# A fused graph-attention and attention kernel: POOL adds five blocks of exponentials a head in place of three, and PE makes two sums a head

## The chip, the cores and the metric

The kernel runs on one core of a Trainium2 chip. The metric is the device time of one execution in microseconds (us), as a median over runs. Engines are named as in the profile: PE multiplies matrices (PEld is its weight load), DVE and POOL work elementwise, ACT evaluates functions, SP issues the DMAs. In the source they are `tensor`, `vector`, `gpsimd`, `scalar` and `sync`.

## What is computed

Sixteen batches of 512 tokens with 128 features pass through a graph attention layer and then through a block of four attention heads with four "experts" each. The change lies in the second part. Cut to what matters, for batch b, head n, expert e and rows s, t:

```python
scores = einsum('bnesd,bntd->bnest', q, k) * d**0.5 + causal
att = softmax(scores, axis=-1)
qkv = einsum('bnest,bntd->bnesd', att, v)
gs = softmax(einsum('bnsf,nef->bnse', out, gate_w) + gate_b, axis=-1)
mixed = einsum('bnsed,bnse->bnsd', out, gs)
hn = layernorm(mixed + resid, ln_g, ln_b)
```

After that come a small two-layer network with a second layernorm, a softmax gate over the heads, and a residual addition.

## The kernel before

**Two phases.** `phase_gnn` computes the graph layer and takes about the first 235 us. `phase_ffn` does the rest and is the one that the change touches.

**Steps and units.** `phase_ffn` runs 18 batch turns (`FIRST` to `LAST`) of four head steps, n = 0 to 3, of 11 units each, u = 0 to 10. Every engine walks through the same steps and units in its own written order, and semaphores tie the engines together. In step n of batch turn bt several heads are at work at once: the current head gets its row maxima (pass 1); the head before it (`begun`) has its first five score blocks exponentiated in units 6 to 10; the head two back (`ending`) has its last five in units 0 to 4. The tail of batch bt-1 (`t1`: gate softmax, mixing, first layernorm) and of batch bt-2 (`t2`: the small network, second layernorm, output) is threaded between them at fixed units.

**Pass 1.** PE multiplies one score tile into one of two banks `b_p1` (L1202); DVE reduces it to row maxima (L921, or L926 for two or four experts at once); PE may run two units ahead of DVE. At a step's end DVE negates the maxima (`negate`, L933 and L935). In unit 1 of the next step PE transposes them (L1267), ACT copies them to `mrow`, and a DMA brings them beside the queries.

**Pass 2.** The causal scores of a head are computed again, transposed, as ten blocks (j, i) with i >= j of 128 keys by 128 queries for all four experts: blocks 0 to 3 have j = 0, blocks 4 to 6 have j = 1, 7 and 8 have j = 2, block 9 has j = 3. PE makes a block (L1219, with L1222 for the diagonal), ACT exponentiates it (L1180) into `prob_0` (j = 0) or `prob_j`.

**Products and sums.** `values(h, j)` multiplies the exponentials of key block j by V into `b_out` (L1239). `sums(h, j)` multiplies them by a matrix of ones into `b_sum` (L1252), which gives the softmax denominators. Before the change POOL adds blocks 4 to 6 to blocks 1 to 3 of `prob_0` (`add`, L875) once `values(h, 0)` has read them. PE then makes three sums: j = 3 (128 columns an expert), j = 2 (256), and j = 0 (512), which holds j = 1 as well. In a step, `values` 1 and 2 stand in unit 4, `values` 3 and the sums 3 and 2 in unit 6, sum 0 in unit 8, and `values(begun, 0)` in unit 10.

**The gate chain of `t1`.** In step 2: PE adds the gate products to `b_sum` (L1305, unit 0), ACT copies the bank to `SG` (L1139, unit 1), PE transposes it (L1334, unit 6), DVE turns it into logits (`weights_1`, L944 and L947, unit 7; `weights_2`, L955 to L963, unit 8), ACT takes the exponential (`gexp`, L1142, unit 9), DVE normalises it (`weights_3`, L970 and L972, unit 10; `weights_4`, L979 and L982, in unit 0 of step 3). In step 3, for each of four row tiles: PE transposes the heads (`natural`, L1340), DVE multiplies by the weights (`weigh`, L990, units 1, 3, 5, 7), POOL adds the experts and the residual in three operations (`mix`, L850, L855, L857, units 2, 4, 6, 8). DVE then sums the rows (`mean`, L998, unit 9), centres them (L1003) in unit 1 of the next step 0, forms the variance (L1008, L1010) in unit 2, POOL raises it to the power -1/2 (`power`, L861, unit 3 of step 0), and DVE multiplies by it (L1014, unit 6), after which PE transposes the result (L1311, through the helper at L1190).

Of the kernel before, what the change touches and what calls it, by code (L numbers as in the profile page):

```python
# [14 lines left out]
T = N // P  # L15
# [5 lines left out]
UNITS2 = 10  # L21
ADDS = T - 1
SUMS = T - 1
# [666 lines left out]
def phase_ffn(nc, t, k, sig, stack):  # L690
# [100 lines left out]
    with nc.Block() as block:  # L791
# [51 lines left out]
        def _(pool):  # L843
# [26 lines left out]
            def add(h, v):  # L870

                pool.wait_ge(S["p2_exp"], h.g * UNITS2 + v + 1)
                pool.wait_ge(S["values"], h.g * T + 1)
                to = prob_0[:, h.n % 2, unit_pass2(v)[1]]
                nc.gpsimd.tensor_tensor(to, to, prob_j[:, v - T], ALU.add).then_inc(S["added"], 1)  # L875

            def body(bt):
                t1, t2 = bt.shift(-1), bt.shift(-2)
                for n in range(NH):
                    ending = Head(bt, n - 2)  # L880
                    for u in range(UNITS):
# [21 lines left out]
                        if n == 3 and t1.real() and u in (2, 4, 6, 8):  # L903
                            mix(t1, u // 2 - 1)
# [4 lines left out]
        def _(dve):  # L909
# [125 lines left out]
            def between(bt, n, u):  # L1035
# [7 lines left out]
                if u == (7, 8, 9, 8)[n] and ending.real():  # L1043
                    dve.wait_ge(S["values"], (ending.g + 1) * T)
                    dve.wait_ge(live_in, (ending.bt.num + 1) * 16 * NE)
                    nc.vector.tensor_tensor(OT[:, ending.bt.par, ending.n], b_out[:], live[:, ending.n],  # L1046
                                            ALU.mult).then_inc(S["OT"], 1)
# [36 lines left out]
                if n == 2 and t1.real():  # L1084
                    if u == 7:
                        weights_1(t1)
                    if u == 8:
                        weights_2(t1)
                    if u == 10:
                        weights_3(t1)  # L1090
                if n == 3 and t1.real():
                    if u == 0:
                        weights_4(t1)
                    if u in (1, 3, 5, 7):
                        weigh(t1, u // 2)
                    if u == 9:
                        mean(mixed_h, sum_a, S["mixed"], (t1.num + 1) * T, S["ln_a"], t1)
# [19 lines left out]
        def _(act):  # L1117
            def between(bt, n, u):
# [17 lines left out]
                if n == 2 and t1.real():  # L1136
                    if u == 1:
                        act.wait_ge(S["gate_mm"], t1.num + 1)
                        nc.scalar.activation(SG[:], b_sum[:], ACT.Copy).then_inc(S["SG"], 1)  # L1139
                    if u == 9:  # L1140
                        act.wait_ge(S["w_chain"], (t1.num + 1) * 5)
                        nc.scalar.activation(gexp[:], logit[:], ACT.Exp).then_inc(S["gexp"], 1)  # L1142
# [44 lines left out]
        def _(pe):  # L1187
# [69 lines left out]
            def between(bt, n, u):  # L1257
                _, begun, ending, nxt, ahead = heads(bt, n)
                t1, t2, nx = bt.shift(-1), bt.shift(-2), bt.shift(1)
# [29 lines left out]
                if ending.real():  # L1289
                    if u == 4:  # L1290
                        values(ending, 1)
                        values(ending, 2)
                    if u == 6:
                        values(ending, 3)
                        sums(ending, 3)
                        sums(ending, 2)
                    if u == 8:
                        sums(ending, 0)
                if u == 10 and begun.real():
                    values(begun, 0)  # L1300
                if n == 2 and u == 0 and t1.real():
# [5 lines left out]
                    ins.then_inc(S["gate_mm"], 1)  # L1307
                if n == 0 and t2.real():
# [22 lines left out]
                if n == 2 and t1.real() and u == 6:  # L1331
# [11 lines left out]
                if n == 2 and t1.real() and u == 10:  # L1343
                    natural(0)
                if n == 3 and t1.real() and u in (2, 4, 6):
                    natural(u // 2)
# [56 lines left out]
```

## Time and profile before

| | |
|---|---|
| time, median of 3 runs | 1269.15 us (1265.04 to 1270.59) |
| profiled execution: time, span | 1270.78 us, 1269.0 us |
| mean granted PE clock, share of full speed | 0.946 |
| PE, PEld, DVE busy | 1114.5, 610.9, 974.3 us |
| ACT, POOL busy | 643.4, 692.6 us |
| L875, the additions on POOL | 192 of 128x512, 254.6 us |

The span runs from the first to the last instruction of the profiled execution. A busy share is an average over both phases and the ends. PE's busy time counts matmuls that overlap in its pipeline, so a busy PE need not be at its peak. Times in the rows below are microseconds from the start of the span.

### The profile page before, as it was taken

To read this page: it belongs to the slowest core of one execution; us is meant where nothing else is said; L and a number is where in the kernel's file an instruction comes from. 1 tells how busy PE (TensorE), PEld (TensorE's weight loads), DVE (VectorE), ACT (ScalarE), POOL (GpSimd) and SP (SyncE) were. 2 spreads that over 40 slices of the span, in tenths; PEclk is the share of its full clock that TensorE was granted. 3 is DMA by queue.
4 is the path that set the end of the run, shared out by engine and by line. 5 is a ranking of instruction groups with operands and counts; after the bars stand their busy time and mean duration, and the time that the engine had idled before them with its cause. 6 is when DMAs were issued, how large, how long until landed. Compare 5 with 4: busy or idle time off the path is not lost.

```text
span 1269.0 us, 22192 instructions
## 1 busy us (share of the span) xinstructions
PE 1114.5 (88%) x7590; PEld 610.9 (48%) x7590; DVE 974.3 (77%) x2573; ACT 643.4 (51%) x1249; POOL 692.6 (55%) x615
## 2 busy tenths in 40 slices
PE   3887888699899999999999999999999999999842
PEld 2554555354545555454545454545454545455421
DVE  4898996567788787878887878887888888887542
ACT  2886886145454555445544555454545454545410
POOL 3576775023455555656565655646564655555653
PEclk8898999589999999999999999999999999999965
DMA  5332340676373746364646465655555464644000
GB/s 149 125 125 84 125 108 1 94 100 93 53 101 62 102 66 94 60 94 59 94 61 94 68 92 77 92 76 83 77 83 78 76 92 61 96 68 57 11 9 8
DMA packets 74528, 99.74 MB, mean 79 GB/s; under 512 B 8240, under 2 KB 35280, under 8 KB 74416
## 3 DMA queue, kind: packets, MB, share of 16 engines
q1 hardware_dynamic: 74416, 98.32, 47.4%
q8 instruction: 61, 1.00, 0.4%
q14 instruction: 51, 0.42, 0.1%
HBM read 21.36 MB, written 4.19 MB: 20 GB/s over the span
## 4 chain that ended last, share of the span: by engine, by line
PE 52%; DVE 22%; DMA 10%; POOL 6%; issue 5%; SPq 2%; ACT 2%; POOLq 0%; DVEq 0%; ACTq 0%
PE b_p L1202 10%; PE b_out L1239 9%; PE b_p L1219 7%; PE b_sum L1252 6%; DVE b_p L921 6%; DMA QS_high<-q 4%; DMA QS_low<-mrow 4%; PE b_tail L1340 3%; PE b_p L1222 3%; PE b_hp L590 2%; PE b_tail L1190 2%; POOL rstd L301 2%; PE b_p L1207 2%; DVE fx L1003 2%; DVE s_row_max L926 1%
## 5 line engine op out<-in xcount | busy, mean ns | idle before, releaser
L921 DVE CUSTOM_DVE_ANT_0 b_p<-b_p,causal 128x512 f32<-128x512 f32 (+1 forms) x512 | 316.5, 634 | 127.2 <-PE b_p L1202 126.9
L875 POOL TENSOR_TENSOR s_prob<-s_prob,s_prob_j 128x512 f32<-128x512 f32 x192 | 254.6, 1349 | 212.5 <-PE b_out L1239 206.9
L1180 ACT ACTIVATE s_prob_j<-b_p 128x512 f32<-128x512 f32 x384 | 219.9, 595 | 166.6 <-PE b_p L1219 111.8
L1180 ACT ACTIVATE s_prob<-b_p 128x512 f32<-128x512 f32 x256 | 152.6, 597 | 246.2 <-PE b_p L1219 146.5
L1202 PE MATMUL b_p<-KS,QS_low 96*128 96x256 f32 (+3 forms) x512 | 176.1, 402 | 21.5 <-DVE s_row_max L921 17.3
L1202 PE MATMUL b_p<-KS,QS_high 96*128 96x256 f32 (+3 forms) x512 | 157.6, 364 | 0.8
L926 DVE TENSOR_REDUCE s_row_max<-b_p 128x2 f32<-128x512 f32 (+1 forms) x192 | 131.9, 687 | 33.6 <-PE b_p L1207 32.6
L1202 PEld LDWEIGHTS b_p<-KS,QS_low 96*128 96x128 f32 x512 | 90.4, 197 | 134.4 <-DVE s_row_max L921 51.6
L1219 PE MATMUL b_p<-QS_low,KS 98*128 98x512 f32 x320 | 141.5, 442 | 7.8 <-DMA QS_low<-mrow 7.8
L1219 PE MATMUL b_p<-QS_high,KS 98*128 98x512 f32 x320 | 142.7, 447 | 2.0 <-ACT s_prob_j L1180 1.4
L1202 PEld LDWEIGHTS b_p<-KS,QS_high 96*128 96x128 f32 x512 | 88.6, 191 | 81.4 <-DVE s_row_max L926 26.0
L1239 PE MATMUL b_out<-s_prob_j,V 128*32 128x384 f32 (+2 forms) x1536 | 113.2, 398 | 0.0
L861 POOL TENSOR_TENSOR rstd_b<-var_b,neg_half 128x16 f32<-128x16 f32 x16 | 46.6, 2911 | 108.0 <-DVE var_b L1010 108.0
L1222 PE MATMUL b_p<-causalT,ident_bf 128*128 128x512 bf16 x256 | 102.0, 398 | 0.0
L301 POOL TENSOR_TENSOR rstd<-var_eps,neg_half 128x8 f32<-128x8 f32 (+1 forms) x20 | 42.7, 2133 | 77.2 <-DVE var_eps L350 77.2
L890 POOL TENSOR_TENSOR h<-h,pmT 128x512 f32<-128x512 f32 x16 | 18.7, 1168 | 98.6 <-ACT h L1153 98.6
L1239 PE MATMUL b_out<-s_prob,V 128*32 128x512 f32 x512 | 69.1, 611 | 3.2 <-DVE OT L1046 1.6
L921 DVE DVE_READ_ACCUMULATOR2_ANT s_row_max<- 128x1 f32 x512 | 71.6, 140 | 0.0
L1219 PEld LDWEIGHTS b_p<-QS_high,KS 98*128 98x128 f32 x320 | 61.8, 194 | 16.1 <-ACT s_prob_j L1180 8.9
L1219 PEld LDWEIGHTS b_p<-QS_low,KS 98*128 98x128 f32 x320 | 63.2, 197 | 12.2 <-issue 10.1
L590 PE MATMUL b_hp<-probT,hs 128*128 128x512 f32 x128 | 65.6, 622 | 3.6 <-DVE probT L371 3.6
L1252 PE MATMUL b_sum<-s_prob,ones_n 128*32 128x512 f32 x512 | 68.2, 604 | 0.0
(170 smaller groups left out, 2091.1 us busy)
## 6 DMA issues: line engine op xcount, KB each, us to landing
QS_low<-q SPq DMA_DIRECT2D x96, 256.0 KB, 5.6
QS_high<-q SPq DMA_DIRECT2D x96, 256.0 KB, 6.7
adj<-in_adj SPq DMA_DIRECT2D x16, 1024.0 KB, 5.4
KS<-s SPq DMA_DIRECT2D x48, 256.0 KB, 5.6
live<-live SPq DMA_DIRECT2D x64, 128.0 KB, 8.7
x_all<-in_x SPq DMA_DIRECT2D x16, 256.0 KB, 5.7
out<-fo SPq DMA_DIRECT2D x16, 256.0 KB, 5.1
QS_low<-mrow SPq DMA_DIRECT2D x32, 16.0 KB
```

What stands on the lines that cost most here:

```text
L301: nc.gpsimd.tensor_tensor(both(rstd, a, c), both(var_eps, a, c), k["neg_half"][:, 0:T * (a + c)].rearrange("p (k t) -> p k t", t=T), ALU.p ...
L590: return nc.tensor.matmul(b_hp[:], hs[:, g.par, m, 0:F], probT[:, m], start=(m == 0), stop=(m == T - 1))
L861: nc.gpsimd.tensor_tensor(out[:], var[:], k["neg_half"][:], ALU.pow).then_inc(out_sem, 1)
L875: nc.gpsimd.tensor_tensor(to, to, prob_j[:, v - T], ALU.add).then_inc(S["added"], 1)
L921: nc.vector.tensor_tensor_reduce(out=src, in0=src, in1=k["causal"][:, N - width:N], scale=1.0, scalar=-3e38, op0=ALU.add, op1=ALU.max, acc ...
L926: nc.vector.tensor_reduce(row_max[:, h.n % 2, es[0]:es[0] + len(es), tile], src, AX.X, ALU.max).then_inc(S["p1_reduced"], 1)
L1180: nc.scalar.activation(prob(h, v).rearrange("p e q -> p (e q)"), b_p2[:, v % 2], ACT.Exp, scale=SCALE).then_inc(S["p2_exp"], 1)
L1202: ins = nc.tensor.matmul(bank[:, i], QS[h.n // 2][0:KROWS, h.n % 2, e, P * tile:P * tile + P], KS[0:KROWS, h.bt.par, h.n, 0:width], start= ...
L1219: ins = nc.tensor.matmul(bank, KS[:, h.bt.par, h.n, P * j:P * j + P], QS[h.n // 2][:, h.n % 2, :, P * i:P * i + P], start=True, stop=(i > ...
L1222: ins = nc.tensor.matmul(bank, k["ident_bf"][:], bcast(k["causalT"][:], 1, NE), start=False, stop=True, skip_group_check=True)
L1239: ins = nc.tensor.matmul(b_out[D * e:D * e + D, P * j:N].rearrange("p (i q) -> p i q", q=P), V[:, h.bt.par, j, D * h.n:D * h.n + D], prob_ ...
L1252: ins = nc.tensor.matmul(b_sum[D * e:D * e + D, P * j:N].rearrange("p (i q) -> p i q", q=P), k["ones_n"][:, h.n], prob_of(h, j, e), start= ...
```

## The change

`ADDS` goes from 3 to 5 and `SUMS` from 3 to 2. POOL now also adds blocks 7 and 8 (j = 2) to blocks 2 and 3 of `prob_0`, one addition in each of units 0 to 4, and each of the two new ones waits for the addition into the same block before it. PE drops `sums(h, 2)`. The collected `sums(h, 0)` goes from unit 8 of the step in which the head ends to unit 4 of the following step (`late`), and `values` 3 with sum 3 from unit 6 to unit 7.

Since the last head's sum now comes later, the gate chain of `t1` is moved: the gate products to unit 4 of step 2, the copy to `SG` to unit 5, its transposition to unit 8, `weights_1` and `weights_2` to units 9 and 10, `gexp` to unit 0 of step 3, `weights_3` and `weights_4` to units 1 and 2, `natural` to units 1, 4, 6, 8, `weigh` to units 3, 5, 7, 9, `mix` to units 4, 6, 8, 10, and `mean` to unit 10. The masked copy of `b_out` (`OT`, L1046) goes from unit 7 to 8 in step 0.

```diff
-ADDS = T - 1
-SUMS = T - 1
+ADDS = 5
+SUMS = 2
...
                 pool.wait_ge(S["values"], h.g * T + 1)
-                to = prob_0[:, h.n % 2, unit_pass2(v)[1]]
+                j, i = unit_pass2(v)
+                if j > 1:
+                    pool.wait_ge(S["added"], h.g * ADDS + [unit_pass2(w) for w in range(T, UNITS2)].index((j - 1, i)) + 1)
+                to = prob_0[:, h.n % 2, i]
...
-                        if n == 3 and t1.real() and u in (2, 4, 6, 8):
-                            mix(t1, u // 2 - 1)
+                        if n == 3 and t1.real() and u in (4, 6, 8, 10):
+                            mix(t1, u // 2 - 2)
...
-                if u == (7, 8, 9, 8)[n] and ending.real():
+                if u == (8, 8, 9, 8)[n] and ending.real():
...
-                    if u == 7:
+                    if u == 9:
                         weights_1(t1)
-                    if u == 8:
+                    if u == 10:
                         weights_2(t1)
+                if n == 3 and t1.real():
+                    if u == 1:
+                        weights_3(t1)
+                    if u == 2:
+                        weights_4(t1)
+                    if u in (3, 5, 7, 9):
+                        weigh(t1, u // 2 - 1)
                     if u == 10:
-                        weights_3(t1)
-                if n == 3 and t1.real():
-                    if u == 0:
-                        weights_4(t1)
-                    if u in (1, 3, 5, 7):
-                        weigh(t1, u // 2)
-                    if u == 9:
                         mean(mixed_h, sum_a, S["mixed"], (t1.num + 1) * T, S["ln_a"], t1)
...
                 if n == 2 and t1.real():
-                    if u == 1:
+                    if u == 5:
                         act.wait_ge(S["gate_mm"], t1.num + 1)
...
-                    if u == 9:
+                if n == 3 and t1.real():
+                    if u == 0:
                         act.wait_ge(S["w_chain"], (t1.num + 1) * 5)
...
+                late = Head(bt, n - 3)
...
-                    if u == 6:
-                        values(ending, 3)
-                        sums(ending, 3)
-                        sums(ending, 2)
-                    if u == 8:
-                        sums(ending, 0)
-                if u == 10 and begun.real():
-                    values(begun, 0)
-                if n == 2 and u == 0 and t1.real():
+                if u == 4 and late.real():
+                    sums(late, 0)
+                if n == 2 and u == 4 and t1.real():
...
+                if u == 7 and ending.real():
+                    values(ending, 3)
+                    sums(ending, 3)
+                if u == 10 and begun.real():
+                    values(begun, 0)
...
-                if n == 2 and t1.real() and u == 6:
+                if n == 2 and t1.real() and u == 8:
                     pe.wait_ge(S["SG"], t1.num + 1)
...
-                if n == 2 and t1.real() and u == 10:
-                    natural(0)
-                if n == 3 and t1.real() and u in (2, 4, 6):
-                    natural(u // 2)
+                if n == 3 and t1.real() and u in (1, 4, 6, 8):
+                    natural(u // 2 - (u > 1))
```

## Rows read from the trace of the kernel before

**Rows 1.** The page, part 1: busy time, share of the span, instructions.

```profile
PE 1114.5 (88%) x7590; PEld 610.9 (48%) x7590; DVE 974.3 (77%) x2573; ACT 643.4 (51%) x1249; POOL 692.6 (55%) x615
```

**Rows 2.** PE in order of time, one batch: start, length, engine, line, [wait before].

```profile
754.36 0.27 PE L1267 MATMUL b_prep<-ident,minus_max 128*32 128x128 f32 x1
...
756.22 0.66 PE L1340 MATMUL b_tail<-ident,OT 128*128 128x128 f32 x4 [0.58 <-DVE wo L990]
...
761.02 0.83 PE L1252 MATMUL b_sum<-s_prob_j,ones_n 128*32 128x128 f32 x16
...
763.37 1.07 PE L1252 MATMUL b_sum<-s_prob,ones_n 128*32 128x512 f32 x8
...
768.30 0.28 PE L1267 MATMUL b_prep<-ident,minus_max 128*32 128x128 f32 x1
...
771.30 0.44 PE L1202 MATMUL b_p<-KS,QS_low 96*128 96x384 f32 x1 [1.03 <-DVE s_row_max L921]
...
784.00 0.28 PE L1267 MATMUL b_prep<-ident,minus_max 128*32 128x128 f32 x1 [0.41 <-DVE minus_max L935]
...
798.20 0.27 PE L1267 MATMUL b_prep<-ident,minus_max 128*32 128x128 f32 x1
...
814.20 0.27 PE L1267 MATMUL b_prep<-ident,minus_max 128*32 128x128 f32 x1
```

**Rows 3.** Stretches: length, busy PE, PEld, DVE, ACT, POOL, granted clock, DMA share, GB/s.

```profile
754.36:768.30 13.94, 13.31 (x104) 7.39 (x103) 12.43 (x32) 6.38 (x13) 10.29 (x16) 1.00 0.52 79
798.20:814.20 16.00, 15.46 (x120) 9.32 (x119) 12.33 (x36) 8.15 (x17) 8.91 (x8) 1.00 0.67 95
...
826.00:887.00 61.00, 57.68 (x420) 30.83 (x420) 49.09 (x126) 29.86 (x57) 34.14 (x30) 0.97 0.54 78
```

**Rows 4.** PE in order of time: one product group in two batches.

```profile
650.83 2.36 PE L1239 MATMUL b_out<-s_prob_j,V 128*32 128x384 f32 x16
...
772.45 1.28 PE L1239 MATMUL b_out<-s_prob_j,V 128*32 128x384 f32 x16
```

**Rows 5.** DVE in order of time, the same batch as rows 2.

```profile
763.17 0.68 DVE L990 TENSOR_TENSOR wo<-b_tail,weight 128x512 f32<-128x512 f32 x1
...
765.76 0.69 DVE L998 TENSOR_REDUCE sum_a<-mixed 128x16 f32<-128x512 f32 x1
...
769.06 1.52 DVE L1003 SCALAR_TENSOR_TENSOR fx<-sum_a,mixed 128x512 f32<-128x512 f32 x1
...
775.71 0.69 DVE L1014 TENSOR_TENSOR fx<-fx,rstd_a 128x512 f32<-128x512 f32 x1
...
782.73 1.22 DVE L935 SCALAR_TENSOR_TENSOR minus_max<-s_row_max,minus_max 128x16 fp32r<-128x16 f32 x1
...
796.06 0.17 DVE L935 SCALAR_TENSOR_TENSOR minus_max<-s_row_max,minus_max 128x16 fp32r<-128x16 f32 x1
...
809.70 0.22 DVE L957 TENSOR_TENSOR logit<-logit,gate_b 128x64 f32<-128x64 f32 x1
...
812.71 0.17 DVE L935 SCALAR_TENSOR_TENSOR minus_max<-s_row_max,minus_max 128x16 fp32r<-128x16 f32 x1
```

**Rows 6.** POOL in order of time, the same batch.

```profile
765.27 0.45 POOL L857 TENSOR_TENSOR mixed<-mixed,resid 128x128 f32<-128x128 f32 x1
...
782.63 3.75 POOL L875 TENSOR_TENSOR s_prob<-s_prob,s_prob_j 128x512 f32<-128x512 f32 x3 [0.30 <-PE b_out L1239]
...
795.31 2.91 POOL L861 TENSOR_TENSOR rstd_b<-var_b,neg_half 128x16 f32<-128x16 f32 x1 [7.17 <-DVE var_b L1010]
...
813.02 1.28 POOL L875 TENSOR_TENSOR s_prob<-s_prob,s_prob_j 128x512 f32<-128x512 f32 x1 [6.46 <-PE b_out L1239]
```

**Rows 7.** Groups by line and shape, 300 to 1250 us: busy, mean ns, idle.

```profile
L1252 PE MATMUL b_sum<-s_prob_j,ones_n 128*32 128x256 f32 x488 | 38.9, 392 | 0.0
```

**Rows 8.** PE in order of time, the tail after the last head.

```profile
1211.69 1.06 PE L1305 MATMUL b_sum<-OT,gate 128*32 128x512 f32 x8 [0.24 <-DVE OT L1046]
...
1216.40 1.01 PE L1190 MATMUL b_tail<-ident,fo 128*128 128x128 f32 x4 [3.64 <-DVE fo L1079]
```

## The prediction

> **What bounds the kernel now.** I read the page's busy times first [rows 1]. PE leads with 88%, DVE follows with 77%; POOL has room (55%). An average doesn't tell whether PE has slack, so I went to one batch in the middle and read PE in order of time [rows 2]. The transposition of the row maxima, L1267, stands once in each head step, so its starts cut the batch into four intervals, which I name by the step in which they begin: interval 3 from 754.36 to 768.30 (13.94 us), interval 0 to 784.00 (15.70), interval 1 to 798.20 (14.20), interval 2 to 814.20 (16.00), 59.84 in all. The three longest waits of PE there are 0.58 for `weigh`, 1.03 for a row maximum and 0.41 for the negated maxima. So PE sets the pace, but DVE is close behind: busy 12.43 of 13.94 us in interval 3 [rows 3]. Work taken from PE is a gain only as far as DVE can follow. Each of the three waits ends with a DVE operation.
>
> Two more things are to be seen. First, the granted clock. In 5 of the 14 stretches of 61 us between 338 and 1192 us its mean is 0.97, one of them shown [rows 3]; there PE ran at 1.2 GHz in place of 2.4 for some us, after an idle of about 1 us like that at 771.30, and one group of products took 2.36 us in place of 1.28 [rows 4]. Second, DVE against POOL. The negation L935 takes 0.17 us [rows 5], but 1.22 at 782.73, where an addition of L875 had begun at 782.63 [rows 5, 6]: it ended at 783.95, when the first of three additions of 1.25 us was over. L1003 takes 1.52 at 769.06 while POOL adds, L1014 with as many elements 0.69 at 775.71, with no addition running [rows 5]. What these have in common is two operands in SBUF on DVE while POOL runs an addition. I call this the collision.
>
> The Trainium skill (SBUF — State Buffer, Who interferes with whom) states it as a lock: a DVE operation with two SBUF inputs and a POOL operation that reads SBUF exclude each other for the whole instruction. By that rule the negation at 796.06 would have waited for the power operation that ran from 795.31 to 798.22, some 2 us; the row shows 0.17 [rows 5, 6], so here the rule holds for the additions and not for that operation. Priced by the rule, the moved operations would meet the power operation too; I charge them for the additions alone.
>
> **Removed from PE.** `sums(h, 2)`, 8 matmuls a head. The group of sums 3 and 2 took 0.83 us [rows 2], of which 256 of 384 columns are sum 2: 0.55 us. The bounds are 0.39, one of its matmuls [rows 7], and 0.64, the group's busy time over the 61 heads it holds [rows 7]. Four intervals a batch save 2.2 us, and all 64 heads 35 us if PE alone counted.
>
> **Moved on PE.** Sum 0 (1.07 us [rows 2]) stays within its interval, from unit 8 to unit 4. The gate products (about 1.0, L1305 [rows 8]) go from unit 0 to unit 4 of step 2, so out of interval 1 into interval 2. One group of `natural` goes from interval 2 to interval 3 (0.66 as reported [rows 2], taken at 0.4 because neighbours overlap in the pipeline). ACT's copy to `SG` now stands in unit 5, where it has no exponential; its wait for the gate products costs nothing as long as PE's unit 4 is over 2 us of products without new scores. `gexp` on ACT in unit 0 of step 3 has the exponentials of blocks 6 to 9 queued behind it, and POOL's additions behind those.
>
> **Added on POOL.** Two additions a head at 1.25 us [rows 6], 160 us in all. POOL ends each step's additions before the sum that needs them (unit 4 of the next step), so PE does not wait for them. Behind them queue L894 in step 1 (PE needs it in unit 5, which sum 0 in unit 4 delays by about as much as one addition), L866 to L902 in step 2 (not needed before unit 6 of step 3) and `mix` in step 3 (not needed before `weigh` has run twice more): nothing for these. Their cost is the power operation behind them in step 0 and what they collide with. The wait for the addition into the same block is free: that one is at least two additions back in order, or one for block 8.
>
> **Interval 1** is bound by PE; DVE had idle time there. 14.20 - 0.55 - 1.0 = 12.6.
>
> **Interval 2** is where the chain `weights_1`, `weights_2` meets the end of the step. On PE: 16.00 + 1.0 (gate) - 0.55 - 0.4 (`natural`) - 0.35 (of the 0.54 that PE idles there [rows 3]) = 15.7. Before, the negation ended at 812.88 and the transposition followed at 814.20 [rows 2, 5]: a margin of 1.32. From unit 6 on PE now comes 2.3 us earlier (1.0 for sum 0, 0.55, 0.4, 0.35). DVE gets its last scores some 2.0 us earlier with it, but behind the last `OT` it has `weights_1` and `weights_2` to do (six operations of 0.2 to 0.6 us, 2.2 by my estimate) where only `weights_3` stood (0.45), so its negation ends a mere 0.2 earlier. The margin of 1.32 becomes a wait of 0.8. To that comes the collision. `values(begun, 0)` ends, and POOL's addition starts some 0.2 us later, as at 813.02 [rows 6]; before, the negation was over 0.14 us ahead of it. Now the two short two-operand operations of `weights_2`, L957 (0.22 us [rows 5]) and L963, come about 0.6 us into the first and 0.25 us into the second addition, and wait 0.65 and 1.0. Nothing (if they slip between the additions) and 3.0 (if the negation meets a third) are the bounds; I take 1.65, because the third addition waits for an exponential behind `gexp`. 15.7 + 0.8 + 1.65 = 18.15.
>
> **Interval 3** becomes DVE's. Its 12.43 busy [rows 3] plus `weights_3` (two short operations like L957 [rows 5], 0.45) plus a new wait. Before, `mean` started at 765.76, right when `mix` ended at 765.72 [rows 5, 6], one unit after the last `weigh` (763.17 to about 763.8); from `weigh` to the end of `mix` are 1.95 us. Now only one reduction of 0.6 lies between the last `weigh` and `mean`, so DVE stands for 1.35 us in each batch, with the negation behind it: 14.2. Then collisions: `weights_4` (L979 and L982) now comes in unit 2, in the middle of five additions, and the negation after `mean` meets the first addition of the next head, which starts when `mix` ends. Bounds 0 and 2.75; I take 1.4, one of the two in `weights_4` and half of the last. 15.6. The 0.58 wait of `natural` goes, but PE isn't the bound here.
>
> **Interval 0.** The power operation (2.91 us, as [rows 6]) stands behind four additions in place of three, and the fifth follows it at once. L1014, which started at 775.71 with POOL idle [rows 5], waits for the power operation and so comes just behind the start of that addition: + 1.05 before PE can transpose its result. Sum 0 no longer stands after that point (- 1.0), and half of the final 0.41 is covered: 15.70 + 1.05 - 1.0 - 0.2 = 15.5. Bounds 14.55 (no collision, sum 2 and 0.6 of the 1.03 saved) and 16.2 (L1003 collides for longer).
>
> **Sum.** 12.6 + 18.15 + 15.6 + 15.5 = 61.85 against 59.84, + 2.0 a batch. 15 batches run beside scores: + 30. The waits of PE before the clock fell were about 1 us; the new ones are as long, so I leave the falls as frequent as they are. In the tail PE has no other work: the gate products stood at 1211.69, ahead of the wait for L1190 at 1216.40 [rows 8], and now come behind it with the last sum, 2.1 us at full clock, on the path to the last gate: + 2 (0 to 4). In all + 32: 1270.78 + 32 = 1303 for a profiled execution like this one, and 1301 from the median of 1269.15.
>
> **Rival 1, not slower: the additions miss the moved operations.** If PE's `values(begun, 0)` ends over 1.2 us later against DVE than I work out, `weights_2` and the negation are through before the first addition, as they were before. Then the intervals are 12.6, 16.5, 14.2 and 14.55, 57.85 in all: - 2.0 a batch, - 30 + 2, 1241. For it speaks that L957 shows no waiting before (0.22 us [rows 5], one row of 16 alike); against it, that it stood in unit 8, where POOL has no additions, and that the margin of 0.14 us between 812.88 and 813.02 leaves nothing to give.
>
> **Rival 2: the clock.** Waits of 2 us and more in interval 2 could drop the clock in every batch. A fall costs the 1.08 us that one group lost [rows 4] and about as much on what runs beside it, 2.0 by my estimate; nine or ten more of them give + 19, 1320. With all collisions at their upper bounds besides, the intervals are 12.6, 19.5, 17.0 and 16.2: + 5.4 a batch, near 1350. For it speaks that waits of 1.03 already did it in a third of the batches; against it, that behind these waits PE has little to do until unit 4.
>
> **Rival 3: half of the collisions.** The gains of PE and the wait for `mix` nearly cancel: 1262 to 1285.
>
> **How the numbers follow.** Forecast (1285 to 1315) 0.43, rival 1 (1235 to 1262) 0.25, rival 2 (over 1315) 0.17, rival 3 0.15. The likeliest gives 1301. The range 1240 to 1330 leaves out some 0.1 on either side. This kernel's measurement can tell about 0.5% (6.3 us) from no change. Faster by more: rival 1, 0.25. Within: the lower half of rival 3, 0.09. Slower: 0.66.
>
> **What would show it.** Right: `mean` (L998) waits over 1 us for L857 in most batches; L957, L963, L979, L982 or L1014 have means well over 0.22 and 0.69; PE waits for L935 at L1267 in steps 3 and 0; L1252 without its 256-column group and PE's busy time some 30 us lower; DVE's busy share up. Wrong: those operations keep their lengths and the intervals shrink by 0.5 each; or PE waits at L1252 for POOL, which I cost at nothing.

## The result and the profile after

The changed kernel takes **1375.72 us** (median of 4 runs, 1373.21 to 1376.73) where the kernel before takes 1269.87: ratio 1.0848, 95% interval 1.0825 to 1.0871, slower by 106 us. I had forecast 1301 and at most 1330. The profiled execution of after took 1375.16 us, with a span of 1373.4.

The page, part 1 (busy time, share of the span, instructions), against [rows 1]:

```profile
PE 1146.3 (83%) x7078; PEld 629.5 (46%) x7078; DVE 1018.5 (74%) x2573; ACT 646.3 (47%) x1249; POOL 843.8 (61%) x743
```

PE has 512 matmuls fewer and is busy 32 us *longer*. That can't be work; it is the clock, as the stretches below show.

The loss repeats in every batch, so I measured all four intervals in twelve of them: from start to start of the transposition of the row maxima in PE's order of time (L1267 before, L1272 after), from the 9th to the 57th head.

| us, mean of 12 | interval 1 | interval 2 | interval 3 | interval 0 | batch |
|---|---|---|---|---|---|
| before | 14.20 | 16.60 | 13.94 | 16.08 | 60.82 |
| predicted change | -1.6 | +2.15 | +1.66 | -0.2 | +2.0 |
| after | 12.63 | 20.49 | 17.74 | 17.09 | 67.95 |
| measured change | -1.57 | +3.89 | +3.80 | +1.01 | +7.13 |

From the first transposition to the last (63 intervals) after needs 1047.4 us in place of 943.6, +103.8; from the last one to the end 80.2 in place of 77.7, +2.5. So the batches are the whole story.

PE in order of time, one batch of after (start, length, engine, line, [wait before]), against [rows 2]:

```profile
714.62 0.27 PE L1272 MATMUL b_prep<-ident,minus_max 128*32 128x128 f32 x1
...
718.06 0.66 PE L1194 MATMUL b_tail<-ident,fo 128*128 128x128 f32 x4 [1.39 <-DVE fo L1082]
...
719.62 2.36 PE L1243 MATMUL b_out<-s_prob_j,V 128*32 128x384 f32 x16
...
735.25 0.28 PE L1272 MATMUL b_prep<-ident,minus_max 128*32 128x128 f32 x1 [1.95 <-DVE minus_max L938]
...
753.09 0.28 PE L1272 MATMUL b_prep<-ident,minus_max 128*32 128x128 f32 x1 [2.27 <-DVE minus_max L938]
...
757.83 2.36 PE L1243 MATMUL b_out<-s_prob_j,V 128*32 128x384 f32 x16
...
770.28 0.28 PE L1272 MATMUL b_prep<-ident,minus_max 128*32 128x128 f32 x1 [0.40 <-DVE minus_max L938]
```

There are three long waits in a batch. Each is for DVE: one for the product into `fo`, two for the negation. Both product groups run at half speed (2.36 us in place of the 1.28 of [rows 4]).

DVE in order of time, the same batch, against [rows 5]:

```profile
716.25 1.75 DVE L1082 TENSOR_TENSOR fo<-wo,rstd_b 128x512 f32<-128x512 f32 x1 [0.66 <-POOL rstd_b L861]
...
733.02 0.67 DVE L960 TENSOR_TENSOR logit<-logit,gate_b 128x64 f32<-128x64 f32 x1
...
733.97 0.93 DVE L966 TENSOR_TENSOR logit<-logit,lmax 128x64 f32<-128x64 f32 x1
...
737.41 0.22 DVE L982 TENSOR_TENSOR gexp<-gexp,ginv 128x64 f32<-128x64 f32 x1
...
750.59 0.69 DVE L1001 TENSOR_REDUCE sum_a<-mixed 128x16 f32<-128x512 f32 x1 [1.32 <-POOL mixed L857]
...
751.19 0.62 DVE L936 TENSOR_SCALAR minus_max<-s_row_max 128x16 fp32r<-128x16 f32 x1
...
751.85 1.19 DVE L938 SCALAR_TENSOR_TENSOR minus_max<-s_row_max,minus_max 128x16 fp32r<-128x16 f32 x1
...
763.20 0.69 DVE L1017 TENSOR_TENSOR fx<-fx,rstd_a 128x512 f32<-128x512 f32 x1
```

POOL in order of time, the same batch, against [rows 6]:

```profile
713.31 2.91 POOL L861 TENSOR_TENSOR rstd_b<-var_b,neg_half 128x16 f32<-128x16 f32 x1 [4.98 <-DVE var_b L1013]
716.18 5.41 POOL L878 TENSOR_TENSOR s_prob<-s_prob,s_prob_j 128x512 f32<-128x512 f32 x4
...
732.32 2.50 POOL L878 TENSOR_TENSOR s_prob<-s_prob,s_prob_j 128x512 f32<-128x512 f32 x2 [4.42 <-PE b_out L1243]
...
750.51 3.71 POOL L878 TENSOR_TENSOR s_prob<-s_prob,s_prob_j 128x512 f32<-128x512 f32 x3
```

Read together, DVE has operations inside POOL's additions just before each wait of PE ends: L1082 (1.75 us) behind 716.18, L960 and L966 (0.67 and 0.93 in place of 0.22 each) behind 732.32 and the negation after them, L936 and L938 (0.62 and 1.19 in place of 0.17 each) behind 750.51, the last two after the 1.32 us that `mean` waits for `mix`. Operations that fall outside the additions in this batch keep their lengths: L982 (0.22), L1017 (0.69).

Stretches of after (length, busy PE, PEld, DVE, ACT, POOL, granted clock, DMA share, GB/s), against [rows 3]; the first three lie behind the three waits, the last is the twelve batches:

```profile
719.00:722.00 3.00, 3.00 (x23) 1.11 (x26) 1.53 (x5) 1.75 (x3) 3.00 (x4) 0.58 0.90 131
...
735.25:738.60 3.35, 3.35 (x13) 2.47 (x13) 3.28 (x13) 1.74 (x5) 2.00 (x2) 0.69 0.04 10
...
753.09:756.50 3.41, 3.03 (x7) 1.95 (x8) 3.35 (x9) 1.84 (x5) 1.49 (x2) 0.57 0.02 5
...
361.05:1176.50 815.45, 721.78 (x4704) 389.09 (x4705) 634.01 (x1513) 367.89 (x697) 527.94 (x469) 0.90 0.50 72
```

The same twelve batches of before, in the same view:

```profile
359.47:1089.34 729.87, 693.70 (x5089) 370.80 (x5089) 600.16 (x1513) 365.37 (x697) 415.57 (x373) 0.99 0.56 80
```

Since the engine has only two levels, a mean of 0.99 is 2% of the time at half clock, some 15 us of 730; a mean of 0.90 is 20%, some 160 us of 815. Behind each wait PE, out of work for 1.4 to 2.3 us, is back at 1.2 GHz: behind the first two in eleven of the twelve batches, behind the third in all. Read in slices of 0.5 us, the clock falls 5 times in the twelve batches of before and 34 times in those of after.

### The profile page after: what moved, and what is told of

Same layout as the page of the kernel before. It is cut to its first block, busy times and chain, and to the rows that moved or that the text cites. A ratio compares the mean times of both kernels' runs of the same rounds, so it can differ in the third digit from the quotient of the medians.

```text
span 1373.4 us, 21424 instructions
## 1 busy us (share of the span) xinstructions
PE 1146.3 (83%) x7078; PEld 629.5 (46%) x7078; DVE 1018.5 (74%) x2573; ACT 646.3 (47%) x1249; POOL 843.8 (61%) x743
## 4 chain that ended last, share of the span: by engine, by line
PE 46%; DVE 27%; POOL 8%; issue 8%; DMA 2%; ACT 1%; SPq 0%; POOLq 0%; DVEq 0%; ACTq 0%
PE b_p L1206 9%; PE b_out L1243 9%; PE b_p L1223 6%; DVE b_p L924 5%; PE b_sum L1256 5%; POOL rstd_b L861 3%; PE b_p L1226 3%; DVE s_row_max L929 3%; PE b_tail L1194 2%; DVE OT L1049 2%; DVE fo L1082 2%; DVE wo L993 2%; DVE minus_max L938 1%; PE b_hp L590 1%; PE b_tail L1344 1%
## 5 line engine op out<-in xcount | busy, mean ns | idle before, releaser
L878 POOL TENSOR_TENSOR s_prob<-s_prob,s_prob_j 128x512 f32<-128x512 f32 x320 | 408.2, 1295 | 188.9 <-PE b_out L1243 131.7
L1206 PE MATMUL b_p<-KS,QS_low 96*128 96x256 f32 (+3 forms) x512 | 188.3, 426 | 14.6 <-DVE s_row_max L924 8.3
L1206 PE MATMUL b_p<-KS,QS_high 96*128 96x256 f32 (+3 forms) x512 | 171.7, 392 | 2.3 <-DVE s_row_max L924 0.7
L1223 PE MATMUL b_p<-QS_high,KS 98*128 98x512 f32 x320 | 151.0, 475 | 0.7 <-ACT s_prob_j L1184 0.7
L1243 PE MATMUL b_out<-s_prob_j,V 128*32 128x384 f32 (+2 forms) x1536 | 140.3, 477 | 0.0
L1226 PE MATMUL b_p<-causalT,ident_bf 128*128 128x512 bf16 x256 | 116.0, 453 | 0.0
L1243 PEld LDWEIGHTS b_out<-s_prob_j,V 128*32 128x32 f32 x1536 | 42.1, 124 | 80.6 <-issue 70.8
L1256 PE MATMUL b_sum<-s_prob,ones_n 128*32 128x512 f32 x512 | 76.7, 677 | 0.0
L1272 PE MATMUL b_prep<-ident,minus_max 128*32 128x128 f32 x64 | 18.4, 288 | 69.5 <-DVE minus_max L938 69.5
L850 POOL TENSOR_TENSOR half_sum<-wo 128x256 f32<-128x256 f32 x64 | 47.1, 736 | 40.5 <-DVE wo L993 40.3
```

The costliest lines, as they stand in the source:

```text
L850: ch.step(nc.gpsimd.tensor_tensor(half_sum[:], w[:, :, 0:2], w[:, :, 2:4], ALU.add))
L1206: ins = nc.tensor.matmul(bank[:, i], QS[h.n // 2][0:KROWS, h.n % 2, e, P * tile:P * tile + P], KS[0:KROWS, h.bt.par, h.n, 0:width], start= ...
L1223: ins = nc.tensor.matmul(bank, KS[:, h.bt.par, h.n, P * j:P * j + P], QS[h.n // 2][:, h.n % 2, :, P * i:P * i + P], start=True, stop=(i > ...
L1226: ins = nc.tensor.matmul(bank, k["ident_bf"][:], bcast(k["causalT"][:], 1, NE), start=False, stop=True, skip_group_check=True)
L1243: ins = nc.tensor.matmul(b_out[D * e:D * e + D, P * j:N].rearrange("p (i q) -> p i q", q=P), V[:, h.bt.par, j, D * h.n:D * h.n + D], prob_ ...
L1256: ins = nc.tensor.matmul(b_sum[D * e:D * e + D, P * j:N].rearrange("p (i q) -> p i q", q=P), k["ones_n"][:, h.n], prob_of(h, j, e), start= ...
```

## The experiments

All times stand beside the kernel before run in the same series (medians 1266 to 1270 us). The granted clock is that of the twelve batches. The experiments are told in the order of the questions.

| kernel | us | ratio, 95% interval | int. 1 | int. 2 | int. 3 | int. 0 | batch | clock |
|---|---|---|---|---|---|---|---|---|
| before | 1269.87 | | 14.20 | 16.60 | 13.94 | 16.08 | 60.82 | 0.99 |
| after | 1375.72 | 1.0848 (1.0825 to 1.0871) | 12.63 | 20.49 | 17.74 | 17.09 | 67.95 | 0.90 |
| e1 | 1318.58 | 1.0413 (1.0389 to 1.0436) | 14.32 | 16.17 | 15.90 | 17.34 | 63.73 | 0.95 |
| e2 | 1382.09 | 1.0911 (1.0876 to 1.0946) | 12.89 | 20.14 | 18.50 | 16.74 | 68.27 | 0.91 |
| e3 | 1334.96 | 1.0546 (1.0523 to 1.0568) | 12.60 | 19.61 | 16.57 | 16.09 | 64.87 | 0.98 |
| e4 | 1328.71 | 1.0493 (1.0466 to 1.0520) | 12.61 | 19.03 | 15.03 | 17.92 | 64.60 | 0.95 |
| e5 | 1336.02 | 1.0528 (1.0500 to 1.0557) | 12.62 | 19.70 | 15.23 | 17.09 | 64.64 | 0.95 |
| e6 | 1381.66 | 1.0888 (1.0854 to 1.0922) | 12.63 | 18.84 | 19.97 | 16.78 | 68.23 | 0.91 |
| e7 | 1380.94 | 1.0891 (1.0858 to 1.0925) | 12.63 | 21.29 | 17.66 | 16.70 | 68.28 | 0.90 |
| e8 | 1381.66 | 1.0890 (1.0857 to 1.0923) | 12.63 | 20.88 | 17.15 | 17.71 | 68.38 | 0.90 |
| e9 | 1287.82 | 1.0158 (1.0112 to 1.0203) | 12.62 | 16.98 | 15.03 | 16.90 | 61.53 | 0.96 |
| e10 | 1282.29 | 1.0121 (1.0082 to 1.0161) | 12.62 | 17.03 | 14.00 | 17.77 | 61.42 | 0.97 |
| e11 | 1303.38 | 1.0268 (1.0204 to 1.0332) | 12.62 | 15.99 | 16.29 | 17.76 | 62.66 | 0.96 |
| e12 | 1272.37 | 1.0036 (1.0012 to 1.0061) | 14.20 | 17.76 | 13.94 | 15.25 | 61.16 | 0.97 |

### Which part of the change loses? e1 and e2

e1 is the kernel before with the additions and without sum 2, nothing moved:

```diff
-ADDS = T - 1
-SUMS = T - 1
+ADDS = 5
+SUMS = 2
 ...
                         sums(ending, 3)
-                        sums(ending, 2)
```

> The kernel before, with the five additions and the two sums alone: the collected sum stays in unit 8 of its own step and the gate chain stays where it was. Theory A (the loss comes from the moved gate chain: three PE waits for DVE a batch in steps 2, 3 and 0, with the clock falling behind each): the PE waits of 1.4 to 2.3 us don't appear, PE loses some 0.4 us a head, one more addition ahead of the power operation costs up to 1 us a batch; 1250 to 1280 us. Theory B (the additions themselves cost it, by their load on POOL and their collisions with DVE): 1330 us or more.

e2 is after with three additions and three sums, so the moves alone:

```diff
-ADDS = 5
-SUMS = 2
+ADDS = T - 1
+SUMS = T - 1
 ...
                     sums(ending, 3)
+                    sums(ending, 2)
```

> The changed kernel with three additions and three sums again, so that only the collected sum a head later and the moved gate chain are left. Theory A: most of the loss stays, as the wait of 1.3 us for the mixing ahead of the negation and the late negation in step 3 stay: 1330 to 1385 us. Theory B: the loss goes, 1265 to 1290 us.

The additions alone cost 52 us against the 1266.47 of before in their series, between the two expectations. The waits of DVE and of PE in e1 (us in total, times, longest) say how:

```profile
DVE sum_a L1001 <- POOL mixed L857: 16.0, 16, 2.1
```

```profile
PE b_tail L1193 <- DVE fx L1017: 23.1, 14, 9.6
PE b_prep L1270 <- DVE minus_max L938: 20.9, 28, 2.1
```

In the old places the extra additions stand ahead of `mix` and of the power operation, so `mean` comes late in interval 3 (+1.96 us) and L1017 in interval 0 (+1.26, which holds a fall of the clock in most batches). e2 shows that the moves alone cost all of it, 116 us in the same series. The two parts don't add up: on top of the moves the extra additions, with the sum they replace, cost nothing (after's ratio is even the lower one). e2 has the waits of after, and the operations of `weights_2` are as long under three additions as under five (0.672 and 0.930 us at the median, 0.668 and 0.930 in after):

```profile
PE b_prep L1272 <- DVE minus_max L938: 72.0, 43, 2.9
...
PE b_tail L1194 <- DVE fo L1082: 31.9, 16, 6.8
```

### How much is the clock? e3

e3 keeps the late negation but fills PE's wait for it in steps 3 and 0 with eight matmuls whose result nobody reads (the other waits of that unit now stand ahead of them):

```diff
+                    if n in (0, 3) and t1.real():
+                        for _ in range(8):
+                            nc.tensor.matmul(b_prep[:], k["ident_bf"][:], k["causal"][:], start=True, stop=True)
                     pe.wait_ge(S["minus_max"], begun.g + 1)
```

> The changed kernel with eight extra matmuls of 512 columns (some 1.9 us) that PE runs in steps 0 and 3 ahead of its wait for the negated maxima; their result is never read. The waits for DVE stay, only PE isn't idle in them. If the falls of the clock behind these two waits cost time (some 3.4 us at half speed each, 1.2 to 1.7 us lost if little of it is hidden), 1320 to 1345 us. If the waits alone cost it and PE has slack behind them, 1365 to 1380 us.

1334.96: **41 us come back though PE has more to do and DVE is as late as before**, and the clock is 0.98. Somewhat under a third of it comes in interval 2, where no filler stands: the clock falls there in five batches in place of eleven. PE of e3, one batch:

```profile
695.92 0.28 PE L1275 MATMUL b_prep<-ident,minus_max 128*32 128x128 f32 x1
...
699.35 0.66 PE L1194 MATMUL b_tail<-ident,fo 128*128 128x128 f32 x4 [1.38 <-DVE fo L1082]
...
712.78 1.90 PE L1273 MATMUL b_prep<-causal,ident_bf 128*128 128x512 bf16 x8
...
714.91 0.28 PE L1275 MATMUL b_prep<-ident,minus_max 128*32 128x128 f32 x1 [0.23 <-DVE minus_max L938]
...
729.02 1.90 PE L1273 MATMUL b_prep<-causal,ident_bf 128*128 128x512 bf16 x8
...
731.48 0.28 PE L1275 MATMUL b_prep<-ident,minus_max 128*32 128x128 f32 x1 [0.56 <-DVE minus_max L938]
```

e3 also prices one fall without any edit between the two sides. Its wait for `fo` is 1.37 to 1.39 us in eleven of its twelve batches, but the granted clock over the 5 us behind it is 1.00 in six of these and 0.66 in five (in the twelfth, behind a wait of 1.03, it is 1.00). The 4 us behind that wait, in a batch with the fall (375.58) and in one without (699.35):

```profile
375.58:379.58 4.00, 4.00 (x27) 1.95 (x31) 2.43 (x7) 1.75 (x3) 4.00 (x4) 0.57 0.81 131
699.35:703.35 4.00, 3.99 (x39) 1.75 (x39) 2.47 (x7) 1.75 (x3) 4.00 (x4) 1.00 0.95 129
```

Interval 2 is 20.37 us in the first batch (372.13 to 392.50) and 18.99 in the second (695.92 to 714.91); over the twelve batches it is 20.29 to 20.63 with the fall and 18.99 to 19.02 without. A fall costs the path some 1.4 us here. After itself has one such pair in interval 3: behind the same wait of 1.96 us the clock stays up in one batch, which takes 16.57 us in place of 17.83 to 17.88, 1.3 less.

### Do the collisions make the waits? e4 and e9

e4 holds POOL's first addition back in steps 0 and 3 until the negation is done. e9 also holds it back in step 2 until the product into `fo` is done. No DVE or PE instruction moves:

```diff
                     for u in range(UNITS):
+                        if u == 0 and n in (0, 3) and ending.real() and Head(bt, n - 1).real():
+                            pool.wait_ge(S["minus_max"], Head(bt, n - 1).g + 1)
+                        if u == 0 and n == 2 and t2.real():          # e9 alone
+                            pool.wait_ge(S["yn_b"], t2.num + 1)      # e9 alone
                         if ending.real() and u < ADDS:
```

> The changed kernel, where POOL's first addition in steps 0 and 3 waits for the negation of the maxima, so that no addition runs beside the logits and the negation. If the collisions with these operations (some 1.1 us in step 3, 1.4 us in step 0) are on the path: the two waits of PE shrink from 2.0 and 2.3 us to some 0.8 each, 1330 to 1345 us with the clock still falling, 1280 to 1310 us where it no longer falls. If the collisions are hidden: 1370 to 1380 us.

> The changed kernel, where POOL's first addition waits for the negation in steps 0 and 3 (as in the run e4_adds_wait) and, new, in step 2 for L1082, so that no addition runs beside these operations. If the collision with L1082 (1.05 us, on the path to PE's wait of 1.4 us in step 2) and the fall of the clock behind it cost time: 20 to 35 us less than with the first two waits alone, 1293 to 1310 us. If it is hidden: 1320 to 1335 us.

e4 gives back 47 us, e9 88 of the 106. e4 lies between the two figures expected for a shorter wait, since something is lost again in interval 0: the power operation now comes later, PE waits 1.97 us for L1019 (0.38 for L1017 in after), and in eleven of twelve batches the clock falls behind that wait. e9 is better than its range. DVE and POOL of e9 in the stretch that answers to 732 to 751 of after:

```profile
696.67 0.23 DVE L966 TENSOR_TENSOR logit<-logit,gate_b 128x64 f32<-128x64 f32 x1
...
697.19 0.23 DVE L972 TENSOR_TENSOR logit<-logit,lmax 128x64 f32<-128x64 f32 x1
697.33 0.17 DVE L942 TENSOR_SCALAR minus_max<-s_row_max 128x16 fp32r<-128x16 f32 x1
697.53 0.18 DVE L944 SCALAR_TENSOR_TENSOR minus_max<-s_row_max,minus_max 128x16 fp32r<-128x16 f32 x1
...
711.76 0.69 DVE L1007 TENSOR_REDUCE sum_a<-mixed 128x16 f32<-128x512 f32 x1 [1.31 <-POOL mixed L857]
712.36 0.17 DVE L942 TENSOR_SCALAR minus_max<-s_row_max 128x16 fp32r<-128x16 f32 x1
712.56 0.17 DVE L944 SCALAR_TENSOR_TENSOR minus_max<-s_row_max,minus_max 128x16 fp32r<-128x16 f32 x1
...
743.51 0.69 DVE L1088 TENSOR_TENSOR fo<-wo,rstd_b 128x512 f32<-128x512 f32 x1 [0.31 <-POOL rstd_b L861]
```

```profile
697.79 6.22 POOL L878 TENSOR_TENSOR s_prob<-s_prob,s_prob_j 128x512 f32<-128x512 f32 x5 [4.97 <-DVE minus_max L944]
...
712.81 5.42 POOL L878 TENSOR_TENSOR s_prob<-s_prob,s_prob_j 128x512 f32<-128x512 f32 x4 [1.09 <-DVE minus_max L944]
```

Each of the operations aimed at has its free length again (0.69 for L1088 against 1.75), and the two waits of PE for the negation fall to 0.81 and 0.87 us. This is the experiment that shows the collision as the cause of most of the loss: the same work in the same order on every engine, only later on POOL. It doesn't remove every collision: in e9 the second operation of `weights_4` (L991) takes 1.20 us and L1023 up to 1.53.

### Can the late operations be put elsewhere? e5 to e8, e10, e11

e5 moves `mean` from the end of step 3 to unit 0 of step 0, behind the negation. e6 moves `weights_2` from unit 10 of step 2 to unit 0 of step 3 and the rest of the gate chain one unit later. e7 moves PE's turn of `fo`, and what follows from it, one unit later in step 2. e8 is all three.

```diff
-                    if u == 10:                                      # e5
-                        mean(mixed_h, sum_a, S["mixed"], (t1.num + 1) * T, S["ln_a"], t1)
+                    if u == 0:
+                        mean(mixed_h, sum_a, S["mixed"], (t2.num + 1) * T, S["ln_a"], t2)
 ...
-                    if u == 10:                                      # e6
-                        weights_2(t1)
                 if n == 3 and t1.real():
+                    if u == 0:
+                        weights_2(t1)
 ...
-                    if u == 3:                                       # e7
+                    if u == 4:
                         pe.wait_ge(S["yn_b"], t2.num + 1)
```

> The changed kernel with the row sum of the mixed tile (mean) moved from unit 10 of step 3 to unit 0 of the next step 0, behind the negation in place of ahead of it. If the wait for the mixing ahead of the negation makes PE's wait of 2.3 us in step 0: that wait falls under 0.5 us, and with it the fall of the clock behind it (1.35 us by the filler run), some 3 to 3.6 us a batch, 1320 to 1335 us. If DVE only stands later for the same sum: 1365 to 1380 us.

> The changed kernel with the logits of the gate (weights_2) moved from unit 10 of step 2 to unit 0 of step 3, behind the negation, and with them the exponential, weights_3 and weights_4 one unit later. If the logits ahead of the negation make PE's wait of 2.0 us in step 3: it falls under 0.5 us and the clock stays up behind it, 1325 to 1345 us. If the wait comes back at the first product with the weights, one unit of work later: 1360 to 1380 us.

> The changed kernel with the transposition of the second layernorm's output (the wait of 1.4 us for L1082 in unit 3 of step 2) moved to unit 4, behind the products, and the copy, the small product and the gate softmax behind it one unit later. If that wait and the fall of the clock behind it cost time: 1335 to 1350 us. If they are covered: 1365 to 1380 us.

> All three of these moves at once. If the three waits and the falls behind them are the loss: the sum of what each gives, 1240 to 1275 us, the clock at 0.97 or more in most stretches beside the scores. If DVE is the bound behind them (its own load with the collisions): 1290 to 1330 us.

Only e5 gains (-40 us, interval 3 -2.5), about what was expected; e6, e7 and e8 end above the worse of their two expectations. In e6 the negation itself now falls into the additions, as DVE shows:

```profile
733.76 1.13 DVE L936 TENSOR_SCALAR minus_max<-s_row_max 128x16 fp32r<-128x16 f32 x1
734.92 1.18 DVE L938 SCALAR_TENSOR_TENSOR minus_max<-s_row_max,minus_max 128x16 fp32r<-128x16 f32 x1
```

PE still waits 1.6 us for it, and the moved operations lie on DVE in interval 3. In e7 DVE stands in the long product all the same, and PE stops one instruction further on, for a row maximum:

```profile
719.03 0.45 PE L1206 MATMUL b_p<-KS,QS_high 96*128 96x384 f32 x1 [2.06 <-DVE s_row_max L924]
```

So a place that is free in the written order is no remedy as long as the additions start there; e8 loses even what e5 had won. e10 and e11 put e5, then e5 and e6, on top of e9.

> The same three waits of the additions, and the row sum of the mixed tile behind the negation (as in the run e5_mean_later). If the collisions and the wait for the mixing are separate causes: another 0.9 us a batch and the fall behind it, 15 to 30 us below the run with the three waits alone, 1265 to 1292 us. If they are one and the same wait: no further gain, within 8 us of it.

> As before it, with the logits moved behind the negation as well (as in the run e6_logits_later, which gained nothing because the negation then met two additions). If the collision was what ate that gain: another 0.8 us a batch, 1250 to 1280 us. If DVE's work behind the negation is the bound in step 3: no gain, or up to 15 us lost.

e10 has the lowest time of the versions with five additions, still 1.0121 (1.0082 to 1.0161). It is 5.5 us below e9, where 15 to 30 were expected of separate causes. Interval 3 does fall to 14.00, but the loss returns in interval 0 (17.77 in place of 16.90): behind `mean`, `centre` (L1012) meets the additions and takes 1.7 us in place of 0.68, PE waits 1.26 to 1.29 us for the row maximum after it, and the clock falls in all twelve batches. e11 wins 1.0 in interval 2 and loses 2.3 in interval 3; it is 21 us above e10, where a gain or at most 15 us of loss was expected (its four runs range from 1290.55 to 1306.84).

### Are the collisions of the kernel before worth removing? e12

The kernel before, with the first addition held back in step 1 until the negation and in step 2 until the product into `fo`:

```diff
                     for u in range(UNITS):
+                        if u == 0 and n == 1 and ending.real() and Head(bt, n - 1).real():
+                            pool.wait_ge(S["minus_max"], Head(bt, n - 1).g + 1)
+                        if u == 0 and n == 2 and t2.real():
+                            pool.wait_ge(S["yn_b"], t2.num + 1)
```

> The kernel before, with POOL's first addition held back at two places alone: in step 1 until the negation of the head that is beginning is done, in step 2 until DVE's product into fo is done. Theory A (the collision costs the kernel before as well, on its path): the negation that took 1.22 us at the end of interval 0 takes 0.17 in every batch and the product into fo 0.69 in place of 1.24, PE's wait for the negation at the transposition of the row maxima falls from 13 times 0.41 to under 2 us in all, and each batch is 0.4 to 0.8 us shorter, some of it by less time at half clock: 1254 to 1265 us, ratio 0.988 to 0.997. Theory B (PE has other work there, so DVE's lost microsecond is hidden): the operations shorten as under A, but the time stays at 0.997 to 1.003. If the additions that are held back come late for the sums in unit 6 or for the addition into y2T in step 1, PE shows a wait for POOL and the ratio is over 1.003.

Every collision aimed at is gone, as the durations in ns (min, median, max) of the two operations in e12 show:

```profile
L939 DVE SCALAR_TENSOR_TENSOR minus_max<-s_row_max,minus_max x64: 174/176/177, 245.5 to 1193.4; 128x16 fp32r<-128x16 f32 x64
```

```profile
L1083 DVE TENSOR_TENSOR fo<-wo,rstd_b x16: 685/690/692, 371.8 to 1261.2; 128x512 f32<-128x512 f32 x16
```

Interval 0 falls by 0.83 us, but interval 2 grows by 1.16, and the time doesn't fall (1.0036, 1.0012 to 1.0061). In interval 2 PE stops for a DMA in seven batches (0.74 to 1.02 us) and for ACT's `fxT` in the other five (0.47 to 0.94). Before has such stops too (up to 0.90), but there the clock falls behind two of them, here behind eleven; the one batch of e12 without the fall takes 16.18 us, no more than before. One wait, and the 3 us behind it, in e12:

```profile
807.58 0.47 PE L1223 MATMUL b_p<-QS_low,KS 98*128 98x512 f32 x1 [0.83 <-DMA QS_low<-mrow]
```

```profile
808.50:811.50 3.00, 3.00 (x32) 2.13 (x20) 0.59 (x2) 0.44 (x2) 1.16 (x2) 0.55 1.08 131
```

The expectation's gain of 0.4 to 0.8 a batch came (15.12 in place of 15.69 in batches at full clock); in another interval it was given back through the clock. None of the three cases of the expectation says that: the ratio is over 1.003, but PE doesn't wait for POOL. Why the clock falls so much more often behind these stops was not tried.

## Why the prediction was wrong

**Right** were the direction and several terms. Interval 1: 12.6 predicted, 12.63 measured, so sum 2 and the gate products together have the size that I gave them. `mean` waits 1.35 predicted, 1.32 in the row above. `weights_2` loses 0.65 and 1.0 predicted, 0.44 and 0.71 measured; PE's wait at its end 2.45 (0.8 + 1.65), measured 1.95. The tail: +2, measured +2.5. PE doesn't wait for the additions as such, as said.

**The step that failed** is in the sum: "The waits of PE before the clock fell were about 1 us; the new ones are as long, so I leave the falls as frequent as they are." My own terms for the new waits were up to 2.45 us and came in every batch; I put three new waits beside one old one and kept the old number of falls. It went from 5 to 34 in twelve batches. I had this as rival 2, at 0.17, with nine or ten more falls in the whole run; even its worst case, near 1350, is 25 us short. With two of the waits filled, e3 has 11 falls and gets back 41 us. Rival 2's argument against itself, that PE has little to do behind these waits, was wrong as well: interval 3 and interval 0 begin at half clock and end later by it (17.74 and 17.09 in after, 16.57 and 16.09 in e3). The price of a fall was nearer: 2.0 by my estimate, 1.4 in interval 2 of e3.

The batches at full clock tell how much the step is worth. The batch of my rows held no fall, so my intervals are those of a batch at full clock. In e3 the batches without a fall take 12.60, 19.00, 16.57 and 15.61 us (the last in five of the six; the sixth takes 14.94): 63.8 in all, where I had 61.85 and after measures 67.95. Of the 6.1 us missing, 4.2 are the clock and 1.9 the other terms, which the next three paragraphs go through. Rows at full clock, first interval 3 of after (the stretch as in [rows 3], and DVE), then interval 0 of e3 (DVE and PE):

```profile
801.89:818.46 16.57, 13.67 (x99) 7.54 (x99) 15.04 (x34) 6.83 (x13) 13.22 (x18) 1.00 0.43 65
...
804.31 1.33 DVE L985 TENSOR_TENSOR weight<-gexp,t_rsum 128x64 f32<-128x64 f32 x1
```

```profile
416.85 1.34 DVE L1017 TENSOR_TENSOR fx<-fx,rstd_a 128x512 f32<-128x512 f32 x1
...
418.25 0.66 PE L1194 MATMUL b_tail<-ident,fx 128*128 128x128 f32 x4 [1.02 <-DVE fx L1017]
```

**Interval 2: the wait that I didn't see** is the third, for `fo`. I wrote of L866 to L902 in step 2 that the additions ahead of them cost nothing, but not of L1082, which is DVE's and waits for the power operation ahead of the additions. With the gate products out of unit 0, PE comes about 1 us earlier to the turn of `fo`, while the power operation still ends at 716.22; L1082 then starts together with the additions and takes 1.75 us. At full clock that makes 19.00 where 18.15 was predicted: the wait of 1.39 less the 0.5 by which the last wait was overestimated is 0.89. The fall behind the wait brings it to 20.49. e9 takes this collision away, and interval 2 drops from the 19.03 of e4 to 16.98.

**Interval 3** was predicted as DVE's busy time plus its wait, 15.6. At full clock that form holds: DVE is busy 15.04 us and waits 1.31 for `mix`, 16.35 of the 16.57. The term that was too small is the collisions, 1.4 within bounds of 0 and 2.75. The negation loses 1.47 (0.62 + 1.19 less two of 0.17) and `weights_4` 1.10 (L985, 1.33 in place of 0.23), 2.57 together. In the other eleven batches of after the total of 1.47 looks like my 1.4, but by luck: PE and the work behind it run at half clock there, L982 and L985 come between two additions (0.22 and 0.23), and DVE isn't full any more (13.93 busy of the 17.84 us from 735.25 to 753.09).

**Interval 0.** The +1.05 for L1014 seems not to be met in after, where the operation (L1017, 0.69 at 763.20) comes after the fifth addition is over. But that is again the clock, 0.80 on average over this interval: in e3's six batches at full clock L1017 does meet the addition (1.34), and PE waits 1.02 for it. Five of these take 15.61, where 15.5 was predicted; the rest of the 17.09 comes with the clock.

**PE's busy time** was to fall by some 30 us and rose by 32, because busy time counts slow matmuls as longer ones. In e10, with the clock at 0.97, it is 1097.3, 17 below before; the saving is real, but it is spent on the waits.

**Also missed** was that the batch of my rows was a short one: 59.84 us, where the mean of twelve, with the five falls, is 60.82.

What was not settled: e9 and e10 remain 1.2 to 1.6% slower. In e9 the batches account for 14 of its 19.5 us of span and the stretch behind the last transposition for 8 (85.8 in place of 77.7; the head is 2.6 shorter). PE still waits 0.81 and 0.87 us for the negation. Behind the 0.87 the clock falls in every batch; then L1023 meets the fifth addition in eight of twelve batches (1.28 to 1.53 us), and PE waits about 1 us for it. Which of these could be won was not tried.

## What to carry to other kernels

When a change creates a wait on the engine that sets the pace, count how often it comes and what clock the engine has behind it: here three waits of 1.4 to 2.3 us a batch cost 7 us a batch, not 2. Before an operation of 0.2 us is moved, look at what runs on the neighbouring engine at its new place; holding the neighbour back at three places, by a wait on a semaphore each, was worth more (88 us) than moving the operation again. And a collision or a wait that is removed elsewhere is a gain only when the next one doesn't stop the same engine just as long (e7, e12). Check collisions in a batch at full clock too: a slow engine shifts the order, and what met in e3 (L985, L1017) slipped past in after.

## What the runs showed of the hardware

- One and the same wait of 1.38 us of PE is followed by a fall of the clock in some batches and by none in others (e3: five of the eleven with this wait; in the two shown 0.57 against 1.00 over the 4 us behind it). A rule by the length of the wait alone doesn't give that.
- An operation of DVE with *one* SBUF operand was held up by POOL's additions too: L936, a multiplication of 16 elements, 0.17 us alone, took 0.62 in after and 1.13 in e6. The prediction counted only operations with two. The Trainium skill (SBUF — State Buffer, Who interferes with whom) has this: a `tensor_scalar` can enter a mode that uses two ports, and can then contend with POOL like an operation with two operands. The two lengths agree with it. A `tensor_reduce` beside the same additions loses nothing: L1001, 0.69 at 750.59.
- A short operation loses up to one whole addition, whatever its own length: 1.0 us on 0.17 (L938, 1.19), 0.71 on 0.22 (L966), 1.06 on 0.69 (L1082, 1.75), beside additions of 1.25 us.
